# FFN weight tables of a Macaron transformer: masks as the moving operand, the table over both partition halves

## What was changed

Mask and diagonal trade places.

The indices are laid out transposed on the host and loaded twice, into partitions 0 to 63 and 64 to 127. A mask now compares the lower half with table value k and the upper half with k + 8, from a per-partition table of scalars. The stationary operand is a pair of diagonals, value k over value k + 8, high part in columns 0 to 63 and low part in 64 to 127; the mask, up to 1376 wide, moves past it in up to three matmuls. Eight steps replace 16. All masks are made by VectorE, into a ring of 12; ScalarE evicts pieces of 64 rows, and VectorE half of the last unit.

```diff
-                IX = sb(ctx, "IDX", [P, 2, FT, D], I32)
-                MK = sb(ctx, "MASKS", [P, 2, LUT, D], F32R)
-                POOL_FROM = 12
-                units = [("gu", gu, o) for gu in range(2) for o in range(FT)]
-                units += [("d", dh, m0) for dh in range(DH) for m0 in range(0, FT, 2)]
+                KV_ = sb(ctx, "LUTK", [P, KPAIRS])
+                DHL = sb(ctx, "DIAGHL", [P, KPAIRS, 2, H], F32R)
+                IX = sb(ctx, "IDX", [P, LUT_COLS], I32)
+                MK = sb(ctx, "MASKS", [P, RING, GU], F32R)
...
+                units = [(0, (FF // 2, FF // 2)), (FF, (FF // 2, FF // 2))]
+                units += [(g * GU, (512, 512, GU - 1024)) for g in range(1, 4)]
+                units += [(4 * GU, (512, 512)), (4 * GU + 1024, (512, 512)), (4 * GU + 2048, (512, 256))]
...
+                        for n, (c0, widths) in enumerate(units):
+                            w = sum(widths)
+                            for half in range(2):
+                                sp.dma_start(IX[H * half:H * half + H, c0:c0 + w],
+                                             t["f_idx"][:, c0:c0 + w]).then_inc(fs[f"idx{n}"], 16)
...
-                        for k in ks:
-                            last = eng.tensor_scalar(MK[0:rows, n % 2, k, 0:w], src, float(k), None, ALU.is_equal)
-                        last.then_inc(done, 1)
...
                     @block.gpsimd
                     def _(pool):
                         start_pool(pool)
-                        for n in range(len(units)):
-                            make_masks(pool, n, range(POOL_FROM, LUT), fs["masks_pool"])
-                            if n == 4:
-                                ln_rstd_pool(pool, 0)
+                        ln_rstd_pool(pool, 0)
...
+                            for k in range(KPAIRS):
+                                q = n * KPAIRS + k
+                                if q >= RING:
+                                    dve.wait_ge(fs["mask_used"], q - RING + 1)
+                                dve.tensor_scalar(MK[:, q % RING, 0:w], IX[:, c0:c0 + w], KV_[:, k:k + 1], None,
+                                                  ALU.is_equal).then_inc(fs["masks"], 1)
+                                if n == 0:
+                                    diag_lo(k)
...
-                                for k in range(LUT):
-                                    mm = pe.matmul(dst, MK[0:rows, n % 2, k, cols], DHL[0:rows, k, :, 0:w],
-                                                   start=k == 0, stop=k == LUT - 1)
-                                mm.then_inc(fs["sums"], 1)
...
+                                for i, w in enumerate(widths):
+                                    mm = pe.matmul(PS[:, unit_bank(n, i), 0:w], DHL[:, k, :, :], MK[:, q % RING, c:c + w],
+                                                   start=k == 0, stop=k == KPAIRS - 1)
+                                    c += w
+                                mm.then_inc(fs["mask_used"], 1)
...
+                        for n in range(N_UNITS):
+                            for i in range(len(units[n][1])):
+                                act.wait_ge(fs["mask_used"], (n + 1) * KPAIRS)
+                                evict(lambda dst, src: act.activation(dst, src, ACT.Copy), n, i, parts_of(n, "act"))
```

More of the change, by code:

```diff
@@ L39 @@
 LUT = 16
+LUT_COLS = 4 * 2 * FF + -(-FF // 64) * D
 NS, NR, EF, TOPK = 2, 16, 176, 4
@@ L72, in constants @@
     c["c_maskT"] = c["c_mask"].T.copy()
+    c["c_lutk"] = (np.arange(LUT // 2) + LUT // 2 * (q[:, None] >= P // 2)).astype(np.float32)
     m = np.arange(1, HEADS + 1, dtype=np.float32) * np.float32(8.0 / HEADS)
@@ L221, in kernel_program @@
         fs = {n: sem("f_" + n) for n in (
-            "lut", "idx_first", "idx_gate", "idx_up", "idx_down", "masks_dve", "masks_pool", "sums", "sums_used", "diag_hi", "diag_lo",
+            "lut", "idx0", "idx1", "idx2", "idx3", "idx4", "idx5", "idx6", "idx7", "masks", "mask_used", "sums_used", "diag_hi", "diag_lo",
             "gate", "up", "silu", "h", "hh", "hl", "h_used")}
@@ L284, in ffn_weights @@
         def ffn_weights(keep):
-            WG = sb(keep, "WGU", [P, 2, 2, DH, FF], F32R)
+            WG = sb(keep, "WGU", [P, 2, DH, 2 * FF], F32R)
             WD = sb(keep, "WD", [P, 2, FT, D], F32R)
+            H = P // 2
+            KPAIRS = LUT // 2
+            GU = 2 * FF
+            RING = 12
             with ExitStack() as ctx:
-                LB = sb(ctx, "LUTB", [P, LUT])
-                DHL = sb(ctx, "DIAGHL", [P, LUT, 2, P], F32R)
-                IX = sb(ctx, "IDX", [P, 2, FT, D], I32)
-                IXD = sb(ctx, "IDXD", [P, DH, FF], I32)
-                MK = sb(ctx, "MASKS", [P, 2, LUT, D], F32R)
-                POOL_FROM = 12
-                units = [("gu", gu, o) for gu in range(2) for o in range(FT)]
-                units += [("d", dh, m0) for dh in range(DH) for m0 in range(0, FT, 2)]
[L299 to L306, removed]
@@ new lines, in ffn_weights @@
+                LB = sb(ctx, "LUTB", [P, KPAIRS])
+                KV_ = sb(ctx, "LUTK", [P, KPAIRS])
+                ID2 = sb(ctx, "IDENT2", [P, H])
+                DHL = sb(ctx, "DIAGHL", [P, KPAIRS, 2, H], F32R)
[4 more added lines that the diff above has]
+                units += [(4 * GU, (512, 512)), (4 * GU + 1024, (512, 512)), (4 * GU + 2048, (512, 256))]
@@ new lines, in ffn_weights, with unit_bank, pieces_of @@
+                N_UNITS = len(units)
+                FIRST_DOWN = N_UNITS - 3
+                DVE_TAIL = N_UNITS - 1
+                def unit_bank(n, i):
+                    return 2 + 3 * (n % 2) + i
+                def pieces_of(n, i):
+                    c0, widths = units[n]
+                    c = c0 + sum(widths[:i])
+                    if n < FIRST_DOWN:
+                        g, c = divmod(c, GU)
+                        return [(H, slice(0, widths[i]),
+                                 lambda part: WG[H * (g % 2):H * (g % 2) + H, part, g // 2, c:c + widths[i]])]
+                    m = (c - 4 * GU) // 512
+                    rows = [min(H, FW[m] - H * half) for half in range(2) if FW[m] > H * half]
+                    return [(rows[half], slice(D * half, D * half + D),
+                             lambda part, half=half: WD[H * half:H * half + rows[half], part, m, :])
+                            for half in range(len(rows))]
@@ new lines, in evictions, with parts_of, evict @@
+                def evictions(n, parts):
+                    return sum(len(pieces_of(n, i)) for i in range(len(units[n][1]))) * len(parts)
+                def parts_of(n, eng):
+                    if n == DVE_TAIL:
+                        return (0,) if eng == "act" else (1,)
+                    return (0, 1) if eng == "act" else ()
+                def evict(op, n, i, parts):
+                    for rows, cols, dst in pieces_of(n, i):
+                        for part in parts:
+                            op(dst(part), PS[H * part:H * part + rows, unit_bank(n, i), cols]).then_inc(fs["sums_used"], 1)
@@ L308, in ffn_weights, with used_by @@
+                def used_by(n):
+                    return sum(evictions(u, (0, 1)) for u in range(n + 1))
                 with nc.Block() as block:
@@ L352, in _, with diag_lo @@
                         start_dve(dve)
-                        for n in range(len(units)):
-                            make_masks(dve, n, range(POOL_FROM), fs["masks_dve"])
-                            if n == 0:
-                                for k in range(LUT):
[L357 to L361, removed]
+                        def diag_lo(k):
+                            dve.wait_ge(fs["diag_hi"], k + 1)
+                            dve.scalar_tensor_tensor(out=DHL[:, k, 1, :], in0=ID2[:], scalar=LB[:, k:k + 1],
+                                                     in1=DHL[:, k, 0, :].bitcast(F32), op0=ALU.mult,
+                                                     op1=ALU.subtract).then_inc(fs["diag_lo"], 1)
@@ new lines, in _ @@
+                        dve.wait_ge(fs["lut"], 16 * 5)
+                        for n, (c0, widths) in enumerate(units):
+                            w = sum(widths)
+                            dve.wait_ge(fs[f"idx{n}"], 32)
+                            for k in range(KPAIRS):
[6 more added lines that the diff above has]
+                                    diag_lo(k)
+                            if n == 2:
@@ L362, in _ @@
                                 first_stats_dve(dve)
-                            if n == 6:
+                            if n == 3:
                                 ln_norm_dve(dve, 0, 0, 0)
-                            if n == 10:
+                            if n == 5:
                                 ln_lo_dve(dve, 0, 0, (0, 1))
+                        n = DVE_TAIL
+                        for i in range(len(units[n][1])):
+                            dve.wait_ge(fs["mask_used"], (n + 1) * KPAIRS)
```

(49 more changed lines are left out.)

## The computation

```python
def _ghost_linear(x, idx, lut):          # idx: gate, up [688, 256]; down [256, 688]
    w = lut[idx]
    return jnp.einsum('bsh,oh->bso', x, w)
gate = _ghost_linear(x, gate_idx, lut)
up = _ghost_linear(x, up_idx, lut)
h = jax.nn.silu(gate) * up
return _ghost_linear(h, down_idx, lut)
...
x = x + 0.5 * ffn0(layernorm(x));  x = x + attn0(layernorm(x));  x = x + 0.5 * ffn0(layernorm(x))
x = x + 0.5 * moe(layernorm(x));   x = x + attn1(layernorm(x));  x = x + 0.5 * moe(layernorm(x))
```

## Where the time went without the edit

| | us |
|---|---|
| median of 3 runs (lowest, highest) | 1539.47 (1538.22, 1544.37) |
| profiled execution, its own time | 1543.39 |
| its span in the trace | 1541.6 |
| TensorE matmul busy in the span | 1415.6 (92%), 9384 matmuls |
| VectorE, ScalarE, GpSimd busy | 772.4, 629.9, 573.5 |

### One profiled run, no edit

One profiled execution on the slowest core, in us unless ns is written; L12 is line 12 of the kernel. 1 busy time (PEld: TensorE's weight loads), 2 busy tenths in 40 slices (PEclk: granted clock), 3 DMA queues, 4 the chain that ended last, 5 costly groups with the idle time before them and its releaser, 6 DMA issues. The chain is left out here.

```text
span 1541.6 us, 24238 instructions
## 1 busy us (share of the span) xinstructions
PE 1415.6 (92%) x9384; PEld 1148.7 (75%) x9384; DVE 772.4 (50%) x1558; ACT 629.9 (41%) x1113; POOL 573.5 (37%) x528
## 2 busy tenths in 40 slices
PE   5899978999997998999999995999998799999998
PEld 5888856666655887888888883666665588888888
DVE  6754447777742353553333324877673374433322
ACT  2123223544552323644444441454455354535343
POOL 6853254333301331544443445312300154434444
PEclk9899988999996998999999997999999699999999
DMA  3000025334400001632222124111110263222223
GB/s 112 1 1 1 0 52 87 60 63 63 63 2 0 1 1 60 186 111 69 81 65 81 64 69 100 22 33 43 32 32 1 70 194 92 78 75 72 81 71 108
DMA packets 58051, 92.40 MB, mean 60 GB/s; under 512 B 13456, under 2 KB 19568, under 8 KB 57872
## 3 DMA queue, kind: packets, MB, share of 16 engines
q1 hardware_dynamic: 49552, 79.49, 18.8%
q0 software_dynamic: 5120, 8.92, 3.6%
q10 hardware_dynamic: 3264, 2.43, 0.5%
HBM read 67.93 MB, written 2.36 MB: 46 GB/s over the span
## 5 line engine op out<-in xcount | busy, mean ns | idle before, releaser
L676 POOL TENSOR_TENSOR HLM<-HFM,HHM 128x512 fp32r<-128x512 f32 x176 | 240.7, 1369 | 271.5 <-ACT HHM L642 271.4
L765 DVE TENSOR_TENSOR HFM<-HR,GB 128x512 f32<-128x512 f32 x176 | 126.9, 724 | 334.6 <-POOL HLM L676 166.5
L1158 ACT ACTIVATE PT<-PS 128x512 f32<-128x512 f32 (+1 forms) x352 | 179.7, 557 | 192.1 <-PE PS L1367 145.1
L202 PE MATMUL PS<-W,HHM 128*128 128x256 f32 (+1 forms) x800 | 232.4, 291 | 15.0 <-POOL HLM L676 15.0
L202 PE MATMUL PS<-XH,W 128*128 128x512 f32 (+1 forms) x472 | 197.4, 418 | 33.7 <-DVE W L1170 17.3
L203 PE MATMUL PS<-W,HLM 128*128 128x256 f32 (+1 forms) x800 | 227.9, 285 | 0.0
L204 PE MATMUL PS<-W,HHM 128*128 128x256 f32 (+1 forms) x800 | 227.9, 285 | 0.0
L1224 DVE TENSOR_REDUCE NM<-PS 128x2 f32<-128x1024 f32 (+3 forms) x224 | 196.3, 911 | 49.6 <-PE PS L1333 47.8
L629 ACT ACTIVATE HR<-PS,B 128x512 f32<-128x512 f32 (+1 forms) x200 | 137.4, 687 | 146.1 <-PE PS L204 144.9
L203 PE MATMUL PS<-XH,W 128*128 128x512 f32 (+1 forms) x472 | 192.3, 408 | 0.0
L204 PE MATMUL PS<-XL,W 128*128 128x512 f32 (+1 forms) x472 | 191.3, 405 | 0.0
(11 more groups left out here) (142 smaller groups left out, 2517.9 us busy)
## 6 DMA issues: line engine op xcount, KB each, us to landing
GB<-gates SPq DMA_DIRECT2D x64, 256.0 KB, 3.3
WRAW<-in_m_w SPq DMA_DIRECT2D x50, 256.0 KB, 3.5
QZ<-QKH SPq DMA_DIRECT2D x128, 64.0 KB, 2.6
GB<-gates SPq DMA_DIRECT2D x32, 224.0 KB, 3.0
GB<-gates SPq DMA_DIRECT2D x32, 192.0 KB, 2.7
KS<-QKH POOLq DMA_DIRECT2D x80, 64.0 KB, 3.8
GB<-gates SPq DMA_DIRECT2D x32, 160.0 KB, 2.6
QZ<-QKL SPq DMA_DIRECT2D x64, 64.0 KB, 3.7
```

Source lines behind the costliest of these rows:

```text
L202: pe.matmul(psum, w_hi, x_hi, start=start, stop=False)
L676: pool.tensor_tensor(HL[0:w, k % 2, :], h_tile(k), HH[0:w, k % 2, :].bitcast(F32), ALU.subtract).then_inc(ms["hl"], 1)
L765: dve.tensor_tensor(HF[:, k % 2, :], HR[:, k % BANKS, :], GB[:, n % NG, :], ALU.mult).then_inc(ms["h"], 1)
L1158: act.activation(PT[:, m % RING, 0:w], PS[:, 4 + m % 2, 0:w], ACT.Exp, scale=0.25).then_inc(A["exp"], 1)
```

## A guess before measuring

VectorE's compares were to bound the FFN-weight stage: masks from 7.5 us, compares 44, other work and waits 9, tail 2.5, so the FFN starts near 63, 44 us earlier; later phases unchanged, 1495 us, range 1483 to 1528.

## Timing with the edit

New time over old: 0.9768, so faster.

| | before | after |
|---|---|---|
| median, us (lowest, highest; runs) | 1538.85 (1531.7, 1544.37; 4) | 1504.55 (1502.69, 1509.71; 4) |
| profiled execution, its own time | 1543.39 | 1502.69 |
| its span | 1541.6 | 1500.9 |
| first FFN weight load, us from the span's start | 107.64 | 70.30 |
| span behind that point | 1433.96 | 1430.6 |

The ratio of the times is 0.9768, 95% interval 0.9743 to 0.9793: about 36 us less (0.0232 x 1538.85), between 32 and 40. The FFN starts 37.3 us earlier, so the gain lies in the stage that builds the weights.

What follows compares the result with a forecast made beforehand.

Steps and rivals of the forecast that it cites:

- The stage before is bound by TensorE, 576 matmuls 158 ns apart.: FFN-weight stage before the change: TensorE sets the pace, with 576 matmuls from 15.6 to 106.5 us.
- VectorE then sets the pace, not TensorE.: FFN-weight stage after the change: VectorE's compares, at 44 us, outlast TensorE's moving columns, at 33 us.
- The compares take 44 us.: VectorE's 64 compares, 66,560 elements per partition: 31 us plus fixed parts, or 58 us if everything scales; taken as 44.
- If the table scalar halves the rate, 1521 us.: Slow case for VectorE's compares: 0.95 ns per element with the table scalar, about 70 us of compares, time near 1521.
- Masks start at 7.5 us, and the diagonals, LayerNorm pieces and waits cost 9 us.: FFN-weight stage: masks start at about 7.5 us (6.8 before); diagonals, LayerNorm pieces and waits among compares add about 9.
- tail: End of the FFN-weight stage: the last evictions and the way into the FFN, about 2.5 us.
- TensorE at half its rate would cost up to 15 us.: Slow case for TensorE in the FFN-weight stage: its columns need 66 us at half rate, costing up to about 15.
- Slower, if every compare pays the LayerNorm line's mean of 627 ns for 256: Strongest way to slower: VectorE's table-scalar compares take 163 us in all, time near 1613 us; slower given 0.02.

## Looking back

### Why the prediction was right, and where it missed 9.6 us

The forecast was 1495 us, range 1483 to 1528, against 1504.55 measured. The main cause is the one it named: the stage that builds the FFN weights has half the steps, and ends 37.3 us earlier (first FFN weight load at 70.30 instead of 107.64 us). With one table value per step, and all else as changed, that load came at 113.29 us and the kernel took 1545.9 us, against 1538.98 before. So in the new layout the packing of two values into the two partition halves carries the gain. Against the kernel before, it is TensorE's work that halves: 137,216 moving columns (512 matmuls of 256 and 64 of 96) become 66,560. The elements of all masks hardly change (71,168 per partition on VectorE and GpSimd together, now 66,560 on VectorE), but 64 wide compares make them instead of 288 narrow ones.

Of the 9.6 us, 7.3 are in this stage, which the forecast had end at 63 us; the other 2.3 are within the spread of the runs (1502.69 to 1509.71). The steps of the forecast, in short:

- "The stage before is bound by TensorE, 576 matmuls 158 ns apart." Mostly right. But 8.6 us of that stage were TensorE's waits within it, and with all masks of the old kernel made by VectorE alone the FFN started 9.1 us earlier. The forecast saw that compares are quicker without GpSimd and used it for VectorE's price; it did not see that GpSimd cost the old kernel time. Nor did it see the clock: over some 20 us of this stage (its windows at 44 to 54 and 74 to 84 us had a mean granted clock of 0.52 and 0.51) TensorE ran at 1.2 instead of 2.4 GHz, which cost up to 10 us (an estimate, half of the 20).
- "VectorE then sets the pace, not TensorE." Right. With compares of 344 or 512 columns instead of 688 to 1376 and the same matmuls, the FFN started 13.7 us earlier still, at 56.59 us; a step then took TensorE 0.63 us against VectorE's 0.846.
- "The compares take 44 us." Right: 44.0 us busy. Eight compares of 1376 came 0.846 us apart and eight of 512, in the kernel with narrow compares, 0.397 apart ((3.26 - 0.481) / 7, where 481 ns is the median compare there). That is 0.52 ns per element and 0.13 us fixed. The forecast had 0.46 (its own rows give 0.45), about 0.1 us fixed and, by its sum, another 0.1 for the table scalar. So the exact hit is in part luck: the elements cost 34.6 us and not 31, the fixed parts 8.3 and not 13, and the last 1.1 us fall where compares do not follow each other directly.
- "If the table scalar halves the rate, 1521 us." It did not. With the table value as a constant in the instruction, and GpSimd idle, 16 compares of 256 took 3.32 us and 16 of 176 took 2.65: 0.52 ns per element and 0.07 us fixed. The table scalar kept the rate, and the fixed part grew to 0.13 us. The Trainium skill's page "VectorE: DVE Perf Modes", section "The perf-mode tier table (the rule you actually need)", lists fp32 `tensor_scalar` within SBUF at its 2x mode, with 1227 ns for 2048 elements. From the 931 ns that 1376 elements took here, 0.52 ns for each further one gives about 1280 ns for 2048 (an estimate), which agrees with that level.
- "Masks start at 7.5 us, and the diagonals, LayerNorm pieces and waits cost 9 us." Here the sum failed. The first compare began at 10.37 us, when the table of scalars landed, which ScalarE issues as the fifth of its ten loads, and VectorE then stood idle for 7.92 us behind ScalarE, which issued four loads of X for 12.49 us (3.17 before) ahead of the diagonals. The other work between the compares was only 5.5 us. In sum: start 10.4 (forecast 7.5), compares 44.0 (44), idle and other work 13.4 (9), tail 2.5 (2.5), together 70.3 against 63. With X issued by SyncE instead, the FFN started at 63.30 us and the kernel took 1495.69 us: the forecast's number, without the stall that it had not looked for. That it meets the number so closely is luck as well: the start was 11.4 and not 7.5, and the other work 5.1 and not 9.
- "TensorE at half its rate would cost up to 15 us." The granted clock stayed at 1.00 in every 10 us window up to 70 us; only the first FFN matmuls ran low (below). With X issued by SyncE it fell to 0.50 for some 3.4 us inside the stage (32 to 36 us), and the FFN still started 7.0 us earlier: while VectorE sets the pace, it cost nothing that can be seen.
- "Slower, if every compare pays the LayerNorm line's mean of 627 ns for 256", 1613 us. That mean did not carry over: compares of 1376 took 931 ns. GpSimd, beside which compares of 256 had taken up to 492 ns, ran a single instruction between the start-up and the FFN, and the LayerNorm line itself took 408 ns on average in this stage, against a median of 407 in the whole kernel before.

Left open: how the 37.3 us divide between the packing and the rest of the change. Two kernels that would tell were not tried. One is the packing with the old orientation (mask stationary). The other is a moving mask with one value per step on blocks of 128 index rows. The unpacked kernel that was run kept blocks of 64 rows, so half of each of its compares could not match, and VectorE's elements doubled to 133,120. On 128 rows VectorE would keep 66,560 elements and TensorE have 133,120 columns, about 60 us at the measured 0.45 ns (an estimate). The old stage needed 91 us for its matmuls (15.6 to 106.5), so part of the gain might be had without the packing.

### What to carry to other kernels

A one-hot product that is laid out over half the partitions can hold two table values at once. Here that halved the compares and TensorE's columns against the same layout with one value, and was worth 43.0 us. When TensorE's work is cut, price the engine that makes its operand next, per instruction and per element: here it took over the limit at once. And read the issue order of each queue at a kernel's start: here ScalarE did nothing else in the 12.49 us in which it issued four loads, and the diagonals that stood behind them in its program, with VectorE behind those, had to wait.

### What the runs showed of the hardware

- The issue of the same four loads of X (512 KB each) held ScalarE for 3.17 us as the first entries of its queue (the kernel before), 12.49 us behind six small loads (the changed kernel); SyncE took 6.87 us for them behind ten index loads. Which of the loads ahead makes the difference was not tried.
- In these compares a scalar read from a table cost a fixed price and no rate: 0.52 ns per element with it and without, 0.13 us fixed with it and 0.07 without. Durations say the same: compares of 512 had a median of 481 ns; at 0.52 ns per element one of 256 would take about 348 ns (an estimate), 64 more than the 284 with the value as a constant.
- Behind the stage that VectorE paces, TensorE's clock was low for a moment. These are FFN matmuls of the changed kernel, up to and after the change of pace:

```profile
71.41 0.63 PE L205 MATMUL PS<-XH,WGU 128*128 128x512 f32 x1
71.83 0.63 PE L206 MATMUL PS<-XH,WGU 128*128 128x512 f32 x1
...
74.51 0.39 PE L207 MATMUL PS<-XL,WGU 128*128 128x512 f32 x1
74.74 0.40 PE L205 MATMUL PS<-XH,WGU 128*128 128x512 f32 x1
```

  The first come 0.42 us apart, the later ones 0.23; from 71 to 74 us the granted clock was 0.50, which is 1.2 GHz of 2.4. The windows of 10 us around them (columns: busy time and count of PE, PEld, DVE, ACT, POOL, then the mean granted clock):

```profile
60.00:70.00 10.00, 8.48 (x30) 4.17 (x28) 9.09 (x17) 5.21 (x14) 0.00 (x0) 1.00 0.00 0
70.00:80.00 10.00, 9.67 (x35) 7.79 (x36) 4.37 (x14) 3.86 (x6) 2.36 (x3) 0.83 0.01 2
```

  Before it, TensorE had waited a little at each step and then 1.85 us for the end of the stage. The same low stretch followed the stage with X issued by SyncE and the one with one value per step, where VectorE paced too. In the kernel with narrow compares, where TensorE had run without such gaps and then waited 2.12 us, the clock stayed at 1.00, and the first FFN matmuls came 0.23 us apart from the third on. The loss is about 1.4 us (seven matmuls, 0.2 us each).
- The kernel before lost more to the clock, inside its stage, from its 96-column matmuls on (same columns):

```profile
40.00:50.00 10.00, 7.92 (x42) 7.86 (x43) 6.61 (x21) 0.50 (x2) 7.38 (x8) 0.67 0.01 2
...
70.00:80.00 10.00, 8.46 (x50) 8.26 (x48) 6.01 (x25) 1.02 (x3) 8.13 (x6) 0.71 0.00 1
```

  The first fall came shortly after TensorE had waited 3.06 us, the second after 1.54 us, each time with 96-column matmuls running. What decides is not shown: a wait of 2.39 us inside the stage was followed by a low clock with X issued by SyncE, and one as long in the changed kernel was not.
